# Five load slots for the weight statistics, and the mixed attention tile copied by ScalarE in both halves

### What is the reference?

```python
# per token: qkv of 16 heads; attention is over the 16 heads of the same token
qkv = (layernorm(x) @ W_qkv).reshape(b, s, 3, 16, 128)
q, k, v = qkv[:, :, 0], qkv[:, :, 1], qkv[:, :, 2]
scores = einsum('bshd,bsHd->bshH', q, k) / sqrt(128)
attn = einsum('bshH,bsHd->bshd', softmax(scores), v).reshape(b, s, 2048)
x = x + layernorm(attn @ W_out + b_out)
# ternary feed-forward: gamma is the mean of |w| over the whole matrix
quant = lambda w: clip(round(w / (mean(abs(w)) + 1e-8)), -1, 1)
h = layernorm(x)
hidden = sigmoid(h @ quant(w1).T) * (h @ quant(w2).T)
x = x + layernorm(hidden @ quant(w3).T)
```

### What was edited?

Two more buffers join the rotation of the gamma loads: the two halves of `ttok`, seen as f32. `ttok` holds the layer norm's output tiles before they are transposed, and the loads use its keys, so that either waits for the other. In the first half's attention, the copy of the mix from PSUM to `t1f` goes to ScalarE, as it already did in the second half.

```diff
+    ttf0 = AT("ttf0", [128, 1024], F32, 44736)
+    ttf1 = AT("ttf1", [128, 1024], F32, 48832)
...
+        b.wait_ready("scalar", ("pmix",))
         dst = atf[:].rearrange("p (h gg t) -> p gg t h", h=16, t=8)[:, bt * 4:(bt + 1) * 4, :, :]
         src = pmix[:].rearrange("p (g t h) -> p g t h", t=8, h=16)
-        if chunk == 0:
-            b.wait_ready("vector", ("pmix",))
-            m_de = b.emit("vector", lambda e, d=dst, s=src:
-                          nc.vector.tensor_copy(d, s), inc="sV")
-        else:
-            b.wait_ready("scalar", ("pmix",))
-            m_de = b.emit("scalar", lambda e, d=dst, s=src:
-                          nc.scalar.activation(d, s, AF.Copy), inc="sS")
+        m_de = b.emit("scalar", lambda e, d=dst, s=src:
+                      nc.scalar.activation(d, s, AF.Copy), inc="sS")
         b.consumed(("pmix",), m_de)
         if chunk == 0:
             _gamma_step(b, ctx, 3)
...
+    ttokF = (ctx["ttf0"], ctx["ttf1"])
     slots = [(xstg[:, 0:1024], ("xstg", 0)),
              (xstg[:, 1024:2048], ("xstg", 1)),
-             (xcF[:, 0:1024], ("xcst",))]
+             (xcF[:, 0:1024], ("xcst",)),
+             (ttokF[0][:, 0:1024], ("ttok", 0)),
+             (ttokF[1][:, 0:1024], ("ttok", 1))]
...
-        sap, hkey = slots[i % 3]
+        sap, hkey = slots[i % 5]
         b.wait_free("gpsimd", hkey)
         m_l = b.emit("gpsimd", lambda e, d=sap[:, 0:width],
                      s_=wsrc[s * 128:(s + 1) * 128, p0:p0 + width]:
-                     e.dma_start(out=d, in_=s_), inc=f"dG{i % 3}", inc_k=16)
+                     e.dma_start(out=d, in_=s_), inc=f"dG{i % 5}", inc_k=16)
```

### What did one profiled run look like?

The page is one execution under the profiler, slowest core; times in us unless marked ns, Lnnn a source line. Parts: engine busy times, 40 slices in busy tenths (PEclk is TensorE's granted clock), DMA queues, the critical chain, the costliest instruction groups (busy, mean ns, idle before and its releaser), DMA issues.

```text
span 4904.7 us, 46940 instructions; the slowest of 8 cores (4855.6 to 4904.7 us)
## 1 busy us (share of the span) xinstructions
PE 3281.8 (67%) x15948; PEld 1560.0 (32%) x15948; DVE 1589.2 (32%) x2655; ACT 999.7 (20%) x1141; POOL 713.0 (15%) x1037
## 2 busy tenths in 40 slices
PE   2777723640899643573238878888966887887993
PEld 1333322210444333331113333333422333333441
DVE  3111176126666788755730000000022000000004
ACT  1566654320455322100000000000000000000000
POOL 1111122210344333333300000000000000000000
PEclk9898855775999755595569999989987898998996
DMA  7898876974688766669632121216453212122445
GB/s 139 238 264 257 254 216 196 292 225 140 199 249 250 218 183 191 182 196 202 185 102 60 52 69 52 62 50 127 86 139 96 59 52 69 52 56 64 94 88 154
DMA packets 734761, 718.42 MB, mean 146 GB/s; under 512 B 307776, under 2 KB 619200, under 8 KB 732352
## 3 DMA queue, kind: packets, MB, share of 16 engines
q0 software_dynamic: 120592, 438.37, 30.1%
q10 hardware_dynamic: 368768, 151.02, 12.7%
q1 hardware_dynamic: 245168, 126.03, 10.5%
HBM read 545.43 MB, written 157.29 MB: 143 GB/s over the span
## 4 chain that ended last, share of the span: by engine, by line
PE 50%; DMA 26%; DVE 13%; issue 7%; ACT 2%; ACTq 1%; SPq 0%; DVEq 0%; POOL 0%; POOLq 0%
PE pbig L1116 21%; PE pbig L1194 9%; DMA wsf<-wqkv 9%; DMA xstg<-w 7%; PE pscore L1116 6%; PE pbig L528 4%; PE pbig L722 3%; PE pscore L1194 3%; DVE stats L374 3%; DMA bandw2b<-qw2T 3%; DMA bandw2a<-qw2T 2%; DMA wsf<-w 2%; DVE xcst L953 2%; DVE xcst L958 1%; PE ptb L995 1%
## 5 line engine op out<-in xcount | busy, mean ns | idle before, releaser
L528 PE MATMUL pbig<-t1f,wsb 128*128 128x512 bf16 x3072 | 722.2, 397 | 138.2 <-DVE wsb L484 135.2
L1194 PE MATMUL pbig<-hid,band 128*128 128x512 bf16 x2112 | 462.3, 381 | 22.9 <-DMA band<-qw3T 22.9
L528 PEld LDWEIGHTS pbig<-t1f,wsb 128*128 128x128 bf16 x3072 | 307.5, 101 | 531.8 <-issue 215.1
L1144 DVE TENSOR_TENSOR hid<-sigst,pbig 128x512 bf16<-128x512 bf16 x88 | 60.6, 688 | 1248.6 <-PE pbig L1116 1248.6
L1116 PE MATMUL pbig<-t1f,bandw1a 128*128 128x512 bf16 x1408 | 311.2, 382 | 171.0 <-DMA bandw1a<-qw1T 171.0
L1127 ACT ACTIVATE sigst<-pbig 128x512 bf16<-128x512 f32 x176 | 105.1, 597 | 1433.0 <-PE pbig L1116 1433.0
L1214 POOL DMA_DIRECT2D yscr<-ttok x64 | 34.6, 541 | 2211.7 <-issue 1657.2
L722 PE MATMUL pbig<-t1f,wsb 128*128 128x512 bf16 x1024 | 276.6, 438 | 86.7 <-DVE wsb L484 86.7
L1116 PE MATMUL pbig<-t1f,bandw1b 128*128 128x512 bf16 x1408 | 307.5, 379 | 0.0
L1116 PE MATMUL pbig<-t1f,bandw2b 128*128 128x512 bf16 x704 | 205.4, 457 | 141.4 <-DMA bandw2b<-qw2T 141.4
L1116 PE MATMUL pbig<-t1f,bandw2a 128*128 128x512 bf16 x704 | 205.7, 458 | 137.1 <-DMA bandw2a<-qw2T 137.1
(11 more groups left out here) (98 smaller groups left out, 4114.9 us busy)
## 6 DMA issues: line engine op xcount, KB each, us to landing
xstg<-w POOLq DMA_DIRECT2D x294, 512.0 KB, 6.1
wsf<-w POOLq DMA_DIRECT2D x128, 512.0 KB, 6.2
wsf<-wqkv SPq DMA_DIRECT2D x192, 256.0 KB, 7.3
xcF<-w POOLq DMA_DIRECT2D x90, 512.0 KB, 6.6
band<-qw3T ACTq DMA_DIRECT2D x128, 352.0 KB, 5.8
wqkvb<-wsb POOLq DMA_DIRECT2D x48, 512.0 KB, 6.9
wsb<-wqkvb SPq DMA_DIRECT2D x48, 512.0 KB, 6.1
qw1T<-ttok POOLq DMA_DIRECT2D x88, 256.0 KB, 4.8
```

The costliest lines, as they stand in the source:

```text
L528: nc.tensor.matmul(p, w, r, start=st, stop=sp),
L1144: nc.vector.tensor_mul(d, a, p), inc="sV")
L1194: nc.tensor.matmul(p, w, r, start=st, stop=sp),
```

### What were the times without the change?

| what | value |
|---|---|
| two timed executions | 4906.29 and 5196.27 us (median 5051.28) |
| profiled execution | 4906.22 us |
| its span on the slowest core | 4904.7 us (cores 4855.6 to 4904.7) |
| TensorE, VectorE, ScalarE, GpSimd busy | 67%, 32%, 20%, 15% |
| busiest of the page's 40 slices, by DMA traffic | 292 GB/s, from 858 to 981 us |
| first half: layer norm | 0 to 90 us |
| first half: QKV | 90 to 612 us |
| first half: attention | 612 to 841 us |
| first half: output projection | 841 to 1078 us |

### Did it help?

New time over old: 1.0252, so slower.

The change made the kernel slower: 1.0252 times the time before, 95% interval 1.0216 to 1.0287. On the 4906 us before, that is about +124 us, or 5030 us. The profiled execution took 5014.26 us (before 4906.22).

A forecast was written before the change was run, and what follows sets the result against it. The prediction took a serial loop to bound first-half attention: loop +116 us, projection -15, layer norm +3 and QKV unchanged sum to +104 on 4906, or 5010 us, range 4950 to 5055.

The forecast's parts named there:

- The sum: Whole kernel: the stage terms add +104 us to the profiled 4906, giving 5010 us.
- the loop: First half's attention: copy and three Abs join the serial loop, 10.8 us a turn from 7.20, +116 us over 32 turns.
- the projection's term: Output projection: two more load slots quicken the gamma loads although the load queue was nearly full, estimated at -15 us.
- copy plus three Abs: Attention loop on ScalarE: copy 2.5 us and three Abs of 1.06, or 3.2, all lie ahead of the next Exp.
- VectorE's relief there buys nothing: First half's attention: freeing VectorE of its 2.44 us mix copy gains nothing, because VectorE waits for Exp.
- QKV unchanged: QKV stage: load queue at 0.87, held by its own weight loads, so no change.
- layer norm +3 us: First layer norm: two tiles now share buffers with the loads, perhaps +3 us.
- The strongest other way to end: QKV and projection: if slots hold both, 522 to 442 and 237 to 215 us, about 4923 in all; no chance given.

### Where the prediction held, and the step that failed

**The main cause.** The loss is a serial loop that the change made longer. In the first half's attention stage, one turn per batch runs from the copy of the mix (the attention result in PSUM) over the next Exp and VectorE's softmax to the next mix. ScalarE also has three Abs per batch, independent work on weights that are loaded for the gammas. Before, VectorE copied the mix, and the Abs ran on ScalarE beside VectorE's work. The change put the copy, which has to wait for the batch's last matmul, on ScalarE ahead of the three Abs; so the copy, the Abs and the next batch's Exp stood in one line, and VectorE waited for that Exp, 147.8 us in 31 turns on the slowest core, where it was 4.2 before. A turn went from 7.15 to 10.49 us, 31 turns from 221.6 to 325.1 us in the mean of the cores: +103.5 of the +116 us by which the first half grew in the profiled executions. With the copy moved alone, and three load slots as before, the kernel took 1.0215 times the time before, with the same 325.2 us of turns. With the five slots alone, the copy back on VectorE, a turn took 7.04 us and the kernel 4902.5 and 4925.6 us, among the times of the kernel before (4889.9 to 4932.7). With the whole change and only the Abs put ahead of the copy, a turn took 7.45 us and the kernel 1.0033 times the time before. In the trace after, the Exp, whose scores had been there for more than 4 us, starts at 776.32, when the third Abs is done (775.28 + 1.04). The Trainium skill states in "PSUM — Partial Sum Buffer", section "Engine vs sequencer instructions", that ScalarE's, VectorE's and GpSimd's queues are strictly first in, first out. The trace agrees with it.

**The sum.** The prediction said 104 us slower (5010 us). The ratio puts the change at about +124, or 5030 us; the profiled executions give +108 on the slowest core and +116 in the mean of the cores. The direction and the mechanism of the loop held. The step that failed is the projection's term: 15 us quicker was forecast, 10.2 us slower was measured in the mean of the cores. That the sum came close is partly luck: against the +116, the loop was put 15 us too high, and the projection, QKV and the layer norm together 27 us too low.

- *The projection, forecast as 15 us quicker, because two more slots would quicken the gamma loads.* This step failed, and it is the largest error of the sum. The projection took 244.8 us after against 234.6 before. The two other profiles with five slots gave 245.6 and 242.1, so none showed a gain. Whether the slots cost time there is not settled: the copy's move alone, with three slots, gave 241.6.
- *The loop, forecast as 10.8 us a turn and +116 us.* Measured 10.49 us a turn and +103.5 us over 31 turns, and 2.7 us came back at the stage's end. The oversized piece is copy plus three Abs, put at 2.5 + 3.2 = 5.7 us; from the copy's start to the Exp's it was 5.36. The record of the copy lasts 2.45 us, but the next Abs starts 1.95 us after it.
- *"VectorE's relief there buys nothing."* Held, but the prediction misplaced the old copy. It had VectorE's copy overlap the next scores, Abs and Exp, outside the loop. The trace before shows the copy on the loop itself: 2.60 us from its start to the mask, with VectorE never idle between, and the Exp done 0.8 us before the mask. The change took this stretch out and put a longer one in, 6.05 us. Even with the Abs out of the way the new stretch was 2.97 us, so the relief bought nothing. The forecast did not suffer, because it set a new turn built from pieces against a measured old one.
- *QKV unchanged, layer norm +3 us.* The layer norm ended at 91.4 us in both, +0. QKV took 5.0 us more after the change; the profiles with three slots gave 517.4 and 519.4 us, those with five 522.4, 527.6 and 523.1. So it gained nothing, and a small loss by the slots is likely but not proved.
- *The strongest other way to end, in which slots and not bandwidth hold both load stages, and -102 us nearly cancel the loop.* It did not come: neither stage became quicker with five slots.

**Why the slots gained nothing in the projection.** They removed one wait and brought another. TensorE waits there for VectorE's cast of the next weight slab (`wsb`). With three slots the cast waited mostly for the store of an earlier cast slab (`woutb`), which GpSimd issues behind gamma loads that wait for a slot (one store at 903.37 us, right behind a load that was held until 902.84); with five it waited for its own loads (`wsf`). Who waited, in the projection before (841 to 1078 us),

```profile
PE pbig L722 <- DVE wsb L484: 86.7, 16, 7.7
...
DVE wsb L484 <- DMA woutb<-wsb: 46.4, 12, 5.4
...
DVE wsb L484 <- DMA wsf<-wout: 3.9, 2, 2.3
```

and after (955 to 1190 us), where no wait for the store is left:

```profile
PE pbig L719 <- DVE wsb L486: 93.8, 15, 20.0
...
DVE wsb L486 <- DMA wsf<-wout: 59.0, 18, 11.5
```

The same exchange shows on all eight cores: in the mean the cast waited 47.1 us for stores and 4.5 for loads before, and 65.7 for loads alone after; TensorE's wait for it went from 86.4 to 99.6 us. With the copy's move alone and three slots the cast again waited for the stores (54.9 us), with the five slots alone again for the loads (67.0 us). So a wait on the three slots did stand in the projection's way, as the prediction had it; what it missed is that the rate would not rise without it.

The loads were shared out differently, not moved faster. Those issued in the projection window before (843 to 1078 us): tile and source, issuing queue, count, KB each, median us from issue to landing, with the mean rate above them:

```profile
DMA packets 44819, 62.89 MB, mean 268 GB/s; under 512 B 2608, under 2 KB 33328, under 8 KB 44809
...
xstg<-w POOLq DMA_DIRECT2D x36, 512.0 KB, 6.5
wsf<-wout SPq DMA_DIRECT2D x59, 256.0 KB, 7.1
xcF<-w POOLq DMA_DIRECT2D x24, 512.0 KB, 6.2
```

and in the kernel after (955 to 1190 us):

```profile
DMA packets 43665, 62.31 MB, mean 265 GB/s; under 512 B 2590, under 2 KB 32170, under 8 KB 43656
...
wsf<-wout SPq DMA_DIRECT2D x56, 256.0 KB, 12.5
xstg<-w POOLq DMA_DIRECT2D x24, 512.0 KB, 9.5
ttf<-w POOLq DMA_DIRECT2D x24, 512.0 KB, 10.1
...
xcF<-w POOLq DMA_DIRECT2D x12, 512.0 KB, 9.1
```

Both windows hold 60 gamma loads of 512 KB. With five slots such a load took 9.1 to 10.1 us to land instead of 6.2 to 6.5. The projection's own weight loads landed after 12.5 us instead of 7.1. With the slots alone they took 10.7 us at 266 GB/s, with the copy's move alone and three slots 6.5 us at 264 GB/s; so the longer time to landing comes with the slots. The Trainium skill says in "DMA: Bandwidth & Descriptors", section "Issuing engines are not separate DMA queues", that transfers started by different engines run on the same 16 DMA engines and interleave. The numbers agree: more loads in flight from GpSimd's queue lengthened the loads on SyncE's.

### What carries over to other kernels?

Before an operation moves to a less busy engine, write down that engine's order around the new place, and what stands behind the operation while it waits: ScalarE had idle time enough here (busy 121 of 229 us), and the 31 turns still grew by 47%, until the independent work was put ahead of the waiting copy. Judge a stage by its ring of dependences, turn by turn, and not by busy shares. Before adding load buffers, ask whether bytes per second can still rise: here the rate stayed at 265 GB/s, and five slots instead of three only moved the wait to the loads that the critical engine needed.

### What did the runs show that was not expected?

- Consecutive ScalarE instructions overlap in the records: the 2.45 us copy holds up the next instruction's start by 1.95 us, with the first Abs recorded as 1.35 instead of 1.05 us. Copy and three Abs by their durations in the trace before, 2.46 + 3 x 1.06 = 5.64 us, is 0.3 us more than the 5.36 that they took in line.
- Once the loop was made of compute alone, all eight cores agreed: 325.0 to 325.2 us for the 31 turns after the change, and 218.3 to 218.4 with the five slots alone, against 218.9 to 226.6 before. Before, the mask sometimes waited for an Exp that stood behind an Abs whose load came late, 0.7 us in all on the core with the shortest turns and 7.4 on the one with the longest; with the slots alone it never did. This was worth only 3 us in the mean.
